# The first item's score maxima computed as a base product plus the rectified product with a key difference

## The edit

For the 16 units of item 0 alone, the maximum over both halves of the keys is no longer reduced from two banks. VectorE forms k1 - k0 of the first two chunks (`key_difference`), which goes in two fp32r parts by two queues (GpSimd's and ScalarE's) into `kdt`. A unit is then one product with k0 and one with the difference, three PSUM banks for each; ScalarE rectifies the second into `rise`, and VectorE adds and takes the maximum in one `tensor_tensor_reduce` over 512 elements. The last chunk's normalization moves from ScalarE to GpSimd, the queries and keys of batch 2 move behind the maxima of item 0, their second parts behind the values, and banks and buffers are given out anew. Item 1 and all later items keep the old units.

```diff
+ND = HT
+D_BANKS = (2, 4, 1)
+BASE_BANKS = (3, 5, 6)
+V_BANKS = (6, 7, 7, 7)
+FIRST_TURN_BANK = 3
+NRD = 3
+TURN_FIRST_AT = HT + 1
 TURN_MAX_STEP, TURN_MAX_AFTER = BT - LEAD // 2, 2
...
-        pexp = [gate[:, 0, :, :], gate[:, 1, :, :], acc[:, 0, :, :], acc[:, 1, :, :]]
+        pexp = [acc[:, 0, :, :], acc[:, 1, :, :], gate[:, 0, :, :], gate[:, 1, :, :]]
...
+        rise = [spare[:, i, :] for i in range(NRD)]
...
+        def load_difference(queue, a):
+
+            queue.wait_ge(consts_ready, 2 * NBUF + 2)
+            queue.wait_ge(kd_ready, 1)
+            rows = slice(a * HALF, a * HALF + RJ * HD)
+            for i in range(PARTS):
+                for w in range(PARTS):
+                    at = a * HALF + i * PARTS * HD + w
+                    queue.dma_start(kdt[at:at + PARTS * HD - 1:PARTS, :, :].bitcast(F32),
+                                    kd_s[w][rows, :]).then_inc(kd_in[a], 16)
...
+            def normed_last():
+
+                pool.wait_ge(xn_ready, NCH * 2 + 3)
+                pool.wait_ge(coef_ready, 2)
+                for i in range(TC * (NCH - 1), NT):
+                    ins = pool.tensor_scalar(h[:, i, :], x[:, i, :], small[:, 2, 2, i:i + 1], small[:, 2, 3, i:i + 1],
+                                             ALU.mult, ALU.add)
+                ins.then_inc(xn_ready, 1)
+            load_difference(pool, 0)
+            normed_last()
+            quad_v(0)
+            quad_v(1)
+            split_shift(0)
             second_part(2, 0)
             second_part(2, 1)
-            quad_v(0)
             second_part(3, 0)
             second_part(3, 1)
-            quad_v(1)
-            split_shift(0)
             for n in range(NQ):
...
+            def rises(lo, hi):
+
+                for u in range(lo, hi):
+                    if u == 0:
+                        act.wait_ge(kd_ready, 1)
+                    if u >= NRD:
+                        act.wait_ge(m_read, u - NRD + 1)
+                    act.wait_ge(d_mm, u + 1)
+                    act.activation(rise[u % NRD], bank(D_BANKS[u % len(D_BANKS)]), ACT.Relu).then_inc(d_read, 1)
+
             rectify_square(3)
+            load_difference(act, 1)
             stds(2, 2)
             normed(2, 2)
             v_out(0)
+            rises(0, 2)
+            stds(2, 3)
             turn_copy(TURN_QKV + 2)
+            rises(2, 4)
             v_out(1)
-            stds(2, 3)
-            first_parts(2)
-            normed(2, 3)
+            rises(4, 6)
+            turn_copy(TURN_QKV + 3)
+            rises(6, 8)
             v_out(2)
-            turn_copy(TURN_QKV + 3)
-            first_parts(3)
+            rises(8, 12)
             v_out(3)
+            rises(12, ND)
+            act.activation(warm[:, :], ident[:, 0:1], ACT.Exp)
 
 
             def negate(hn):
...
-            act.activation(warm[:, :], ident[:, 0:1], ACT.Exp)
-            for i in range(2):
-                act.wait_ge(scr_done[i], 2 * STORED)
+            first_parts(2)
+            first_parts(3)
...
+            def key_difference():
+
+                settled(dve.scalar_tensor_tensor(out=kd_part, in0=bank(QK_BANKS[1][1]),
+                                                 scalar=ob_T[:, ROW_B + BK:ROW_B + BK + 1], in1=qk_s[0][:, 1, 0, :],
+                                                 op0=ALU.add, op1=ALU.subtract))
+                dve.sem_inc(kd_mid, 1)
+                settled(dve.tensor_tensor(kd_full, kd_part, qk_s[0][:, 1, 1, :], ALU.subtract))
+                settled(dve.tensor_copy(kd_s[0].bitcast(F32R), kd_full))
+                dve.tensor_tensor(kd_s[1].bitcast(F32R), kd_full, kd_s[0], ALU.subtract).then_inc(kd_ready, 1)
+            def unit_rise(u):
+
+                c, jj, a = u // 4, u // 2 % 2, u % 2
+                at = (2 * a + jj) * TC + c
+                dve.wait_ge(m_mm, M_UNIT[u] + 1)
+                dve.wait_ge(d_read, u + 1)
+                dve.tensor_tensor_reduce(out=rise[u % NRD], in0=bank(BASE_BANKS[u % len(BASE_BANKS)]), in1=rise[u % NRD],
+                                         scale=1.0, scalar=LOWEST, op0=ALU.add, op1=ALU.max,
+                                         accum_out=mx[:, 0, at:at + 1]).then_inc(m_read, 1)
+
...
+            key_difference()
             take_stats(2)
             norm(2, 2)
-            take_tokens(TOK_F1, 3)
-            unit_max(0)
-            dve.wait_ge(tok_read, TOK_F1[3] + 1)
-            chunk_stats(2, 3)
-            unit_max(1)
+            take_stats(3)
+            unit_rise(0)
+            unit_rise(1)
             norm(2, 3)
-            for u in range(2, NU):
+            for u in range(2, ND):
+                unit_rise(u)
+            for u in range(ND, NU):
                 n, at = divmod(u, 2 * HT)
...
+            def rise_pair(p):
+
+                for u in (2 * p, 2 * p + 1):
+                    c, jj, a = u // 4, u // 2 % 2, u % 2
+                    rows = slice(a * HALF, a * HALF + SHIFT_ROW)
+                    if u >= len(D_BANKS):
+                        pe.wait_ge(d_read, u - len(D_BANKS) + 1)
+                    pe.matmul(bank(D_BANKS[u % len(D_BANKS)]), qt[0][rows, 0, jj, c * P:(c + 1) * P], kdt[rows, jj, :],
+                              start=True, stop=True).then_inc(d_mm, 1)
+
+            def base_pair(p):
+
+                for u in (2 * p, 2 * p + 1):
+                    c, jj, a = u // 4, u // 2 % 2, u % 2
+                    rows = slice(a * HALF, a * HALF + SHIFT_ROW)
+                    if u >= len(BASE_BANKS):
+                        pe.wait_ge(m_read, u - len(BASE_BANKS) + 1)
+                    pe.matmul(bank(BASE_BANKS[u % len(BASE_BANKS)]), qt[0][rows, 0, jj, c * P:(c + 1) * P],
+                              kt[0][rows, jj, 0, :], start=True, stop=True).then_inc(m_mm, 1)
...
-            fc(3, TURN_F1, WIDE_F1, 2, KH)
+            fc(3, TURN_F1, WIDE_F1, 2, 3)
+            pe.wait_ge(kd_mid, 1)
+            fc(3, TURN_F1, WIDE_F1, 3, KH)
             proj(2, 0, TOK_F1)
             proj(3, 0, TOK_F1)
             pe.wait_ge(wide_read, WIDE_F1 + KH * NCH)
             v(0)
-            unit(0)
+            pe.wait_ge(qk_in[0], loads(0))
+            for a in range(2):
+                pe.wait_ge(kd_in[a], 16 * PARTS * PARTS)
+            rise_pair(0)
+            base_pair(0)
             turn_h(2, TURN_QKV + 2)
-            unit(1)
+            rise_pair(1)
+            pe.wait_ge(tok_read, TOK_V[0] + 1)
+            base_pair(1)
+            rise_pair(2)
             v(1)
-            unit(2)
+            base_pair(2)
+            rise_pair(3)
+            pe.wait_ge(turned, TURN_QKV + NCH - 1)
+            turn_h(2, TURN_QKV + 3)
+            base_pair(3)
+            rise_pair(4)
+            v(2)
+            base_pair(4)
+            rise_pair(5)
+            base_pair(5)
+            rise_pair(6)
+            v(3)
+            base_pair(6)
+            rise_pair(7)
+            base_pair(7)
+            unit(HT)
             qk(2, 0, 1)
-            unit(3)
+            turn_max(0)
+            pe.wait_ge(tok_read, TOK_V[-1] + 1)
+            unit(HT + 1)
             qk(2, 1, 2)
-            unit(4)
-            v(2, 0, 2)
-            unit(5)
-            v(2, 2, TC)
-            unit(6)
-            unit(7)
-            pe.wait_ge(full_ready, 2)
-            turn_h(2, TURN_QKV + 3)
-            unit(8)
-            v(3, 0, 2)
-            unit(9)
+            unit(HT + 2)
+            pe.wait_ge(full_ready, 1)
             qk(3, 0, 1)
-            unit(10)
-            unit(11)
+            unit(HT + 3)
             qk(3, 1, 2)
-            unit(12)
-            v(3, 2, TC)
-            unit(13)
-
-            pe.wait_ge(full_ready, 4)
-            pe.wait_ge(tok_read, TOK_V[-1] + 1)
-            for u in range(PAIRED, HT + LEAD, 2):
-                if u == TURN_FIRST_AT:
-                    turn_max(0)
-                if u > PAIRED:
-                    pe.wait_ge(m_read, LEAD_READ[u])
-                    keep_busy(SPARE_BANKS[u], 3)
-                max_unit(u)
-                max_unit(u + 1)
-                for keys in range(2):
-                    max_mm(u, keys)
-                    max_mm(u + 1, keys)
+            unit(HT + 4)
+            keep_busy(FIRST_TURN_BANK, 2)
+            unit(HT + 5)
+            keep_busy(FIRST_TURN_BANK, 3)
+            pe.wait_ge(full_ready, 3)
             for hn in range(NI):
```

More of the change, by code:

```diff
@@ L54 @@
 NI = 2 * NQ
+LOWEST = -3.0e38
 NR = 3
@@ L64 @@
 MBANKS = ((4, 5), (6, 7))
-EARLY_MBANKS = ((4, 5), (2, 3))
-LEAD_MBANKS = ((6, 7), (0, 1), (2, 3), (4, 5), (6, 7), (2, 3), (4, 5), (6, 7))
 HT = QH * TC
@@ L140, with turn_bank @@
 WIDE_F2 = WIDE_F1 + KH * NCH
-QK_BANKS = ((2, 3), (4, 5), (0, 1), (0, 1))
+QK_BANKS = ((2, 3), (4, 5), (0, 1), (0, 2))
+def turn_bank(i):
+    return 0 if i == TURN_QKV + NCH - 1 else i % 2
 def e_bank(slot):
+    if slot == E_TURN_MAX[0]:
+        return FIRST_TURN_BANK
     if slot < E_LATE:
@@ L151, in m_banks @@
 def m_banks(slot):
-    if slot < PAIRED:
```

(43 more changed lines are left out.)

## What the kernel has to compute

```python
x = x + mixer(layernorm(x))            # gated convolutions
x = x + ffn(layernorm(x))
# attention
qkv = (layernorm(x) @ qkv_w.T + qkv_b).reshape(B, S, H, 3 * hd).transpose(2, 0, 3, 1)
q, k, v = split(qkv, 3, axis=2)
w = softmax(einsum('hbds,hbdt->hbst', q, k) / sqrt(hd), axis=-1)
attn = einsum('hbst,hbdt->hbsd', w, v)
x = x + attn.transpose(1, 3, 0, 2).reshape(B, S, E) @ out_w.T + out_b
x = x + ffn(layernorm(x))
```

## Baseline

| what | value |
|---|---|
| time, median of 3 | 516.56 us (516.53 to 516.92) |
| the profiled execution's own time | 514.88 us |
| its span in the trace | 513.1 us |
| busy share of the span | PE 96%, DVE 86%, ACT 71%, POOL 15% |
| first maximum of item 0 on DVE | 118.8 us |
| first matmul of the item loop | 145.6 us |

### Its profile

How to read it: one execution, slowest core, us unless ns; L and a number is a source line. 1 busy time by engine, 2 the same in 40 slices (tenths; PEclk the granted TensorE clock), 3 DMA queues, 4 the chain that set the end, 5 groups by cost and what they waited for, 6 DMA issues and landing times.

```text
span 513.1 us, 10422 instructions
## 1 busy us (share of the span) xinstructions
PE 492.3 (96%) x4170; PEld 228.3 (45%) x4170; DVE 442.9 (86%) x634; ACT 365.2 (71%) x705; POOL 78.5 (15%) x107
## 2 busy tenths in 40 slices
PE   7999999999889999999999999999999999998897
PEld 6454466765433334333333333333333333332576
DVE  5999979947989999998999999998999899921873
ACT  2817224456348888888888888888888888889421
POOL 4499800002210010002002000000000000000000
PEclk9999999999979999999999999999999999999999
DMA  8100000054300211002003003002000000000002
GB/s 212 48 3 2 6 3 2 0 210 156 126 3 14 73 43 43 2 19 68 3 3 83 3 3 83 1 2 67 20 1 3 2 2 3 2 3 0 1 20 63
DMA packets 14110, 17.97 MB, mean 35 GB/s; under 512 B 3599, under 2 KB 10174, under 8 KB 13550
## 3 DMA queue, kind: packets, MB, share of 16 engines
q1 hardware_dynamic: 13036, 16.58, 11.0%
q0 software_dynamic: 240, 0.46, 0.5%
q10 hardware_dynamic: 786, 0.27, 0.2%
HBM read 11.70 MB, written 5.24 MB: 33 GB/s over the span
## 4 chain that ended last, share of the span: by engine, by line
PE 88%; ACT 4%; DVE 3%; DMA 2%; SPq 2%; issue 1%; ACTq 0%
PE ps L1420 31%; PE ps L1475 28%; PE ps L1199 8%; PE ps L1209 7%; DVE mx L1061 3%; PE ps L1438 2%; PE ps L1221 2%; PE ps L1186 2%; PE ps L1246 1%; PE ps L1232 1%; PE ps L1395 1%; PE ps L1257 1%; ACT gate L806 1%; DMA fu_n<-in_L_attn_a_fuse_w 1%; PE ps L1459 1%
## 5 line engine op out<-in xcount | busy, mean ns | idle before, releaser
L1061 DVE TENSOR_REDUCE mx<-ps 128x1 f32<-128x1024 f32 x256 | 310.7, 1221 | 17.5 <-PE ps L1420 14.9
L1420 PE MATMUL ps<-kt,qt 62*128 62x512 f32 x512 | 186.0, 449 | 3.1 <-DVE mx L1061 2.7
L1438 PE MATMUL ps<-qt,kt 64*128 64x512 f32 x512 | 183.8, 451 | 0.1
L806 ACT ACTIVATE gate<-ps 128x512 f32<-128x512 f32 x256 | 138.3, 600 | 20.8 <-PE ps L1438 17.8
L806 ACT ACTIVATE acc<-ps 128x512 f32<-128x512 f32 x256 | 138.3, 602 | 18.5 <-PE ps L1438 13.8
L1420 PEld LDWEIGHTS ps<-kt,qt 62*128 62x128 f32 x512 | 76.3, 186 | 100.2 <-DVE mx L1061 67.2
L1475 PE MATMUL ps<-gate,val 128*32 128x256 f32 (+1 forms) x976 | 81.3, 405 | 3.8 <-ACT gate L806 3.8
L1475 PE MATMUL ps<-acc,val 128*32 128x256 f32 (+1 forms) x976 | 80.5, 402 | 0.9 <-ACT acc L806 0.9
L1438 PEld LDWEIGHTS ps<-qt,kt 64*128 64x128 f32 x512 | 75.7, 186 | 11.5 <-ACT gate L806 5.1
L1475 PEld LDWEIGHTS ps<-gate,val 128*32 128x32 f32 x976 | 19.3, 108 | 47.1 <-issue 23.8
L1475 PEld LDWEIGHTS ps<-acc,val 128*32 128x32 f32 x976 | 19.2, 108 | 45.4 <-ACT acc L806 24.1
(11 more groups left out here) (192 smaller groups left out, 415.5 us busy)
## 6 DMA issues: line engine op xcount, KB each, us to landing
qt<-q_scr SPq DMA_DIRECT2D x64, 64.0 KB
kt<-k_scr SPq DMA_DIRECT2D x32, 128.0 KB
x<-in_L_attn_a_x SPq DMA_DIRECT2D x4, 256.0 KB, 5.6
q_scr<-attn SPq DMA_DIRECT2D x4, 256.0 KB, 2.5
k_scr<-attn SPq DMA_DIRECT2D x4, 256.0 KB, 2.6
q_scr<-gate SPq DMA_DIRECT2D x4, 256.0 KB, 2.1
k_scr<-gate SPq DMA_DIRECT2D x4, 256.0 KB, 2.3
qt<-nm_s SPq DMA_DIRECT2D x64, 4.0 KB
```

Source lines behind the costliest of these rows:

```text
L806: act.activation(pexp[step % NPB][:, j, :], bank(e_bank(slot)), ACT.Exp, scale=SCALE).then_inc(e_read, 1)
L1061: dve.tensor_reduce(mx[:, item % 2, at:at + 1], pair(lo), AX.X, ALU.max).then_inc(m_read, 1)
L1420: mm = pe.matmul(bank(m_banks(M_UNIT[u])[keys]), qt[r][rows, half, jj, c * P:(c + 1) * P], kt[r][rows, jj, keys, :], start=True, stop=True)
L1438: pe.matmul(bank(e_bank(slot)), kt[r][rows, jj, s // TC, s % TC * P:(s % TC + 1) * P], qt[r][rows, half, jj, :], start=True, stop=True).th ...
```

## A guess before measuring

VectorE was taken to set the pace from about 118 to 146 us, with 22 maxima ahead of the item loop. Terms -7.0 + 0.5 + 3.0 = -3.5 us took 516.56 to 513.0 us, range 509.8 to 516.2.

## Timing with the edit

Run time went up by 1.6%.

The changed kernel takes 524.46 us (524.06 to 524.65, four runs), the kernel before beside it 516.74 us. The ratio is 1.0161, with a 95% interval of 1.0136 to 1.0186. The profiled execution took 524.06 us and its span is 522.2 us, 9.1 us more than before's; before's profiled execution was among its quick ones (514.88 us), so the medians differ by 7.7 us only. One of thirteen later executions of the kernel before took 525.22 us at a lower granted clock (0.974 in the mean, against 0.990 to 0.997 in the others), a slow one, and is in no comparison.

A forecast was written before the change was run, and what follows sets the result against it.

The forecast's parts named there:

- the loop's start moves the end by the same amount: Behind the loop's start TensorE is full, so what the loop starts earlier should reach the end nearly whole.
- VectorE saves 16 x 0.44 us = 7.0 us: Item 0's units: 16 reductions of 1.22 us become 16 fused add-and-max operations taken at 0.78 us, saving about 7.0 us.
- Keeps up with 0.78 us: Item 0's units: ScalarE's 16 rectifications at 0.60 us keep pace with VectorE's 0.78 us, even with value copies between.
- A hole of 3.0 us before unit 6, from GpSimd's normalization: Normalization, four GpSimd operations of 1.16 us, delays TensorE's transposes; VectorE idles from about 124 to 127 or 128 us: +3.0 us.
- -3.5 us in the sum: Ahead of the item loop: net of saving, transfers and hole, -7.0 + 0.5 + 3.0 us.
- Transfers of the difference cost 0.5 us: Before the first unit: key difference made in VectorE's 5.65 us wait, transfers landing about with kt, 118 us; charged 0.5 us.
- The moved work fits under item 1's six maxima: Behind item 0: ScalarE's four first parts of batch 2, about 5.5 us, end about when the first exponential is due.
- The low clock comes again at no new cost: At 146 to 150 us: clock of 0.50 after a thin TensorE stretch, expected again, nothing charged.
- The strongest way to the other side: Before unit 6: GpSimd's transfers land at 122 us, hole grows, half clock into loop 2 us more: 518.6 us; slower 0.09.

## Afterwards

### Why the prediction was wrong

The forecast was 513.0 us; 524.46 us was measured, on the other side of 516.7 us.

The main cause is TensorE's clock in combination with what had been moved under it. The new units made TensorE wait for ScalarE three times between 120 and 127 us (0.20, 0.52 and 0.51 us; it was busy 5.65 of the 7 us); at 127.6 us its granted clock went from full (2.4 GHz) to half (1.2 GHz) and stayed there until 161.7 us. In that stretch stand the six maxima of item 1 and batch 2's four query and key products, which the change had moved there. They took 17.9 us to the loop's first maximum instead of 7.1 us. Filler matmuls in TensorE's waits (matmuls whose result nobody reads) kept the clock full from 118 to 166 us and brought the time to 517.29 us, level with before (ratio 1.0007, 0.9986 to 1.0029); the same run had two of TensorE's waits earlier in its order, which gives TensorE more to wait for and not less. Fillers among the new units alone did as much (516.47 us in one run); fillers only ahead of the first unit did nothing for the time (524.67 us in one run, the clock fell at 137.4 us). Cutting the four products to 16 columns, with no fillers and a lowered clock under item 1's maxima, brought it to 515.8 us in one run (8.7 us below the changed kernel; 2.0 us of these come from its clock, which fell only at 136.5 us). Either alone brings the time back to about before's, the cut by leaving out work that the kernel before does too; neither gives the forecast gain. Behind the loop's first maximum nothing changed: 366.1 us to the end, against 366.2 us before. So the forecast was right that the loop's start moves the end by the same amount.

Point by point:

- *VectorE saves 16 x 0.44 us = 7.0 us.* The operation was priced too high, 0.78 us against 0.69 us measured and 0.61 us from start to start. VectorE still could not use it, as the chain of waits of the changed kernel shows in the stretch at full clock:

```profile
121.13 0.62 ACT xr L801
...
121.79 0.50 PE ps L1494
122.29 1.10 PE ps L1480 x8
...
123.91 0.60 ACT xr L801
...
124.55 0.50 PE ps L1494
...
126.17 0.60 ACT xr L801
```

  A rectification (ACT, L801) frees a bank, only then TensorE makes the next difference product (L1494), behind it in program order stand the value products (L1480) or the transposes (L1264), and ScalarE has their copy ahead of its next rectification. Pairs of units so follow each other by 2.26 to 2.45 us, 1.13 to 1.23 us a unit, where the old reductions took 1.14 us from start to start. "Keeps up with 0.78 us" was ScalarE's busy time; the round trip is what counts.
- *A hole of 3.0 us before unit 6, from GpSimd's normalization.* The four operations took 1.73 us together, not 4.65 us, and no such hole is there. The round trips above cost VectorE more than that: with the products cut, where the clock held to 136.5 us, it waited 4.7 us for rectifications between the pairs (1.14, 0.95, 1.45 and 1.19 us). A saving priced too low and waits priced too low met by luck: item 0's maxima were done 3.7 us earlier there than before, against -3.5 us in the sum.
- *Transfers of the difference cost 0.5 us.* The first unit started 0.95 us later (118.99 instead of 118.04 us), but what it waited for was a transfer of the keys, 5.11 us on the way after its issue instead of 3.86 us; the difference had landed by 117.2 us at the latest. Whether the eight transfers of the difference slowed that one was not tested.
- *The moved work fits under item 1's six maxima.* This step failed. It counted ScalarE's 5.5 us, which were done at 151.2 us, 4.5 us ahead of the first exponential, and left out TensorE's four products. They take 1.05 us each at full clock, between units of 0.66 us: 1.71 us a unit where VectorE needs 1.22 us. At full clock (fillers among the units) the stretch took 9.6 us instead of 7.1 us, so 2.5 us were lost there even then, 2.2 us of them in the four units with a product.
- *The low clock comes again at no new cost.* This step failed by most. It came 18 us earlier and held 34 us instead of 6.8 us. Item 0's maxima ended 2.0 us later by it (138.1 us against 136.1 us in the run in which the clock held to 136.5 us), and a unit with its product took 3.15 us: 17.9 us for the stretch behind instead of 9.6 us, 8.3 us more. Of these, 6.1 us lie in the four units with a product, the rest behind them, where the changed kernel's own five fillers stand: 2.73 us at half clock, 1.51 us at full clock. With 16 columns left of each product, at half clock, this stretch cost 4.6 us more than before (11.7 us instead of 7.1 us).
- *The strongest way to the other side* named the right mechanism, a TensorE that idles and then runs at half clock, but hung it on GpSimd's queue and charged 2 us for the clock. The queue was not late: all eight transfers were issued by 113.5 us and took 2.1 to 3.7 us. The waits were there without it.

The sum that the traces give, to the loop's first maximum: -3.7 us for item 0 at full clock, +2.5 us for the four products at full clock, +2.0 and +8.3 us for the clock: +9.1 us, and the spans of the two profiled executions differ by 9.1 us (the medians by 7.7 us). Its terms come from single traces. The added fillers are not free: three of them take 0.94 us in a wait of 0.52 us, and with them item 0's maxima end at 139.1 to 140.0 us. That is why the filled kernel is level with before and not better. With a full clock and no fillers the first two terms leave 1.2 us of gain; that is an estimate, and was not measured.

The Trainium skill, page "TensorE: Matmul & The Clock Gate", section "A second HAM failure mode: psum-queue depth-cycling", describes such a case: a kernel that cycles through PSUM banks idles often and briefly between groups of matmuls, and its clock goes back and forth between the two levels. The trace agrees as to the fall: between 120 and 127 us no wait of TensorE was longer than 0.52 us, it was busy 5.65 of 7 us, and the clock fell at 127.6 us, once.

### What to carry to other kernels

When work is taken off the bounding engine by a handshake of three engines, price the round trip along the program orders, and ask whether TensorE's waits in it, short as they are, leave its clock alone. A lowered clock costs most where TensorE has much to do: some 10 us of it among waits on ScalarE cost 2 us here, and 18 us of it under units with fp32 products, and under fillers, 8 us. Work moved "behind" the bottleneck has to be counted on every engine; a product that was free beside VectorE's reductions in one place sets the pace in another, and pays for a fallen clock there. Fillers stand in program order like any other matmul: where they reach the chain of waits, they cost their time, and more of it at half clock.

### What the runs showed of the hardware

- From 138 to 154 us TensorE's records were busy 16.00 of 16.00 us, and the granted clock stayed at 0.50. In the kernel before and in the changed one it returned 6.7 and 6.9 us after the loop's first matmul. The Trainium skill, page "TensorE: Matmul & The Clock Gate", section "What's actually happening", says that the lowered clock is the default state and that activity releases it; in these traces the release came only in the loop, and why not earlier is open.
- The moment of the fall moved between runs with the same thin stretch: 127.6 us in the changed kernel, 137.4 us with fillers only ahead of the first unit, 136.5 us with the products cut, though the instructions among the units were the same in all three (one trace each). So the moment is not set by the instructions ahead of it alone.
- GpSimd's four scaled copies of 128 x 128 took 1.73 us together here, 0.43 us each, where the same operation had a mean of 1.16 us each earlier in the kernel.
